# Delta-rule attention and feed-forward block: row statistics and norm on ScalarE and GpSimd, dense matmuls spread anew, instruction stream of each span padded

### Which function is being tuned?

```python
# x: (2, 4096, 512) f32; 16 heads of 32; feed-forward width 1536
xn = (x - mean(x)) / sqrt(var(x) + 1e-5)                  # per row of 512
q, k, v = heads(xn @ Wq), heads(xn @ Wk), heads(silu(xn @ Wv))
q, k = l2norm(q) * 32 ** -0.5, l2norm(k)
beta = sigmoid(xn @ Wb)
for t in range(4096):                                     # per batch and head
    delta = (v[t] - k[t] @ S) * beta[t]
    S = S + outer(k[t], delta)
    o[t] = q[t] @ S
o = o * rsqrt(mean(o * o) + 1e-5) * o_norm_weight
gate = silu((xn @ fp8(gate_w)) * gate_scale)
up = (xn @ fp8(up_w)) * up_scale
out = x + o @ Wo + ((gate * up) @ fp8(down_w)) * down_scale
```

### What does the change do?

- Sums of the next rows and of their squared distances from the mean come from ScalarE (8 passes with an accumulated output, between the gate tiles 5 to 8); GpSimd makes variance, inverse root and the shift; ScalarE applies the norm, one tile at a time, between its copies in the inverse stage. VectorE's statistics, their aggregation and its norm are gone, and 8 fewer of its instructions are counted in a span.
- Behind each inverse pair stand 10 dense matmuls instead of 8, and in a step of the chain 6 and 7 instead of 7 and 7: 4 x 10 + 8 x 13 = 144, as 4 x 8 + 8 x 14 before.
- Feed-forward tiles 10 and 11 are fused, and their low parts and the high parts of the next rows made, at other places of the chain.
- In every span but the first TensorE's instruction stream is padded, after the ninth half of gate and up, to slot 249 of 256, with at most 15 empty instructions.

```diff
--- before
+++ after
@@ -29,12 +29,12 @@
 DENSE, XT_FIRST = 45, 4
-HIGH_AT, LOW_AT = {1: (0, 1), 3: (2, 3)}, {2: 0, 3: 1, 4: 2, 5: 3}
-SQUARE_AT = {3: (0, 1), 4: (2, 3)}
+HIGH_AT, LOW_AT = {0: 0, 1: 1, 2: 2, 3: 3}, {1: 0, 2: 1, 3: 2, 4: 3}
+SQUARE_AT = {2: 0, 3: 1, 5: 2, 6: 3}
 TILED = 32
 DONE_UW, DONE_CHAIN = 8, 16
-V_STEPS, P_STEPS = 87, 23
+V_STEPS, P_STEPS = 79, 25
@@ -47,7 +47,7 @@
 EARLY_HALVES, EARLY_FUSED = 18, 8
 VK_FIRST = 32
 VK_AT = {ic: range(VK_FIRST + 4 * ic, VK_FIRST + 4 * ic + 4) for ic in range(8)}
-APPLY_LATE = {0: 0, 2: 1}
+SUM_AT, SPREAD_AT = {5: (0, 1), 6: (2, 3)}, {7: (0, 1), 8: (2, 3)}
 Q_SUM_AT, Q_SUM_FIRST = {3: 0}, {4: 1, 6: 2, 7: 3}
 DOWN_FIRST, DOWN_AT = {3: 0, 5: 1}, {6: 2, 7: 3}
 NEWTONS = 3
@@ -58,7 +58,7 @@
 LEAST, STEP_UP = 1.5 * 2.0 ** 14, 2.0 ** 20
 FUSE_FIRST_AT = {22: 0, 27: 1, 32: 2, 36: 3, 41: 4, 46: 5, 52: 6, 58: 7}
 DOWN_PIECE_AT = {14: 2, 18: 3}
-V_SKIPPED, P_SKIPPED, V_CLOSING = 3, 11, 8
+V_SKIPPED, P_SKIPPED, P_CLOSING = 3, 11, 2
 def gate_up_job(half):
@@ -71,7 +71,8 @@
     return job % 4 if job < JOB_DN + 3 else JOB_DN % 4
-FILL_UW, FILL_CHAIN = 8, 7
+FETCH_SLOTS, SPAN_SLOT, PADDING = 256, 249, 15
+FILL_UW, FILL_CHAIN = 10, (6, 7)
 def fill_uw(pair):
@@ -81,7 +82,7 @@
 def fill_at(c, half):
-    return 4 * FILL_UW + (2 * c + half) * FILL_CHAIN
+    return 4 * FILL_UW + c * sum(FILL_CHAIN) + half * FILL_CHAIN[0]
 def dense_order():
@@ -152,6 +153,7 @@
         mv = sb("mv", [P, TILES, 2])
         var_e = sb("var_e", [P, TILES])
         rstd = sb("rstd", [P, TILES])
+        x_sum, x_spread, n_mean, shift = (stats[:, :, i] for i in range(4))
         ident = sb("ident", [P, P])
         causal = sb("causal", [P, CHUNK])
@@ -194,6 +196,7 @@
         fused = [fuse[:, ic % 4, :] if ic // 4 != 1 else qt[:, :, :].rearrange("p n t -> p (n t)")[:, (ic - 4) * TOK:(ic - 3) * TOK] for ic in range(IC)]
         x_parts = mt[:, :].bitcast(F16).rearrange("p (j a d) -> p j a d", j=TILES, a=2)
+        unused = bt[:, :, :].rearrange("p n t -> p (n t)")
         kq_flat = kq[:, :, :, :].rearrange("p n a t -> p (n a t)")
         o_wide = qt[:, :, :].rearrange("p n t -> p (n t)")
         o_half = o_wide.bitcast(F16)
@@ -265,6 +268,7 @@
         on_ready, ohi_ready, olo_ready = sem("on_ready"), sem("ohi_ready"), sem("olo_ready")
         v_step, p_step = sem("v_step"), sem("p_step")
         q_out = sem("q_out")
+        x_summed, x_centred, x_squared = sem("x_summed"), sem("x_centred"), sem("x_squared")
         low_half, high_half = slice(0, P // 2), slice(P // 2, P)
         def parts_of(b):
@@ -506,6 +510,8 @@
                             project_out(j, take(JOB_WO[j]))
                     for half in range(EARLY_HALVES):
                         gate_up(half)
+                        if half == 8 and not opening:
+                            pe.addr_align(FETCH_SLOTS, offset=SPAN_SLOT, max_nops=PADDING)
                     def down(j, first, end):
@@ -570,7 +576,7 @@
                                 last = pairs(T[2 * (c % 2) + b][:, 128 * m:128 * m + 64], state[:, b, m, :, :].rearrange("p e d -> p (e d)"),
                                              kq_flat[:, 64 * pc:64 * pc + 64], b == 1)
                         last.then_inc(tiled_done, 1)
-                        fill(fill_at(c, 0), FILL_CHAIN)
+                        fill(fill_at(c, 0), FILL_CHAIN[0])
                         pe.wait_ge(r_ready, since(STEPS, c + 1))
                         pe.nop(nofuse=True)
@@ -580,7 +586,7 @@
                                 last = quads(T[2 * (c % 2) + b][:, 128 * m + 64:128 * m + 128], vt[:, pc, :],
                                              kpv[:, 0:2, pc * DH:(pc + 1) * DH], b == 1)
                         last.then_inc(tiled_done, 1)
-                        fill(fill_at(c, 1), FILL_CHAIN)
+                        fill(fill_at(c, 1), FILL_CHAIN[1])
             all_spans()
@@ -746,6 +752,31 @@
                             last = nc.scalar.activation(vt[to, 8 * g:8 * g + 8, :], made[src, :, 1, :], ACT.Copy)
                         last.then_inc(u_ready, 1)
+                    def sum_rows(j):
+
+                        act.wait_ge(x_loaded[j // 2], since(16, 32))
+                        act.wait_ge(x_summed, since(TILES, j))
+                        nc.scalar.activation(unused, xs[:, 1 - par, j, :], ACT.Copy, accum_out=x_sum[:, j:j + 1]).then_inc(x_summed, 1)
+
+                    def spread_of_rows(j):
+
+                        if j == 0:
+                            act.wait_ge(x_summed, since(TILES, TILES))
+                            nc.scalar.activation(n_mean, x_sum, ACT.Copy, scale=-1.0 / DM).then_inc(x_centred, 1)
+                        act.wait_ge(x_centred, since(1, 1))
+                        act.wait_ge(x_squared, since(TILES, j))
+                        nc.scalar.activation(unused, xs[:, 1 - par, j, :], ACT.Square, bias=n_mean[:, j:j + 1],
+                                             accum_out=x_spread[:, j:j + 1]).then_inc(x_squared, 1)
+
+                    def norm_rows(j):
+
+                        if closing:
+                            return
+                        act.wait_ge(rstd_ready, since(1, 2))
+                        act.wait_ge(tt_ready, since(2, 2))
+                        nc.scalar.activation(xn[:, j], xs[:, 1 - par, j, :], ACT.Identity, bias=shift[:, j:j + 1],
+                                             scale=rstd[:, j:j + 1]).then_inc(xn_ready, 1)
+
                     act.wait_ge(k_norm_ready, since(1, 1))
                     act.wait_ge(v_ready, since(MS, MS))
                     for n in range(VK_FIRST):
@@ -756,6 +787,10 @@
                             high_part(ic - 1)
                         for n in VK_AT.get(ic, ()):
                             scaled = values_by_k(n)
+                        for j in () if closing else SUM_AT.get(ic, ()):
+                            sum_rows(j)
+                        for j in () if closing else SPREAD_AT.get(ic, ()):
+                            spread_of_rows(j)
                         if opening and ic >= 3:
                             act.wait_ge(wd_rounded, PIECES - GU_PIECES)
                             for row in (2 * ic - 6, 2 * ic - 5):
@@ -763,29 +798,33 @@
                             if row == IC - 1:
                                 ins.then_inc(wd_ready, 1)
                     scaled.then_inc(vk_ready, 1)
-                    for g in range(4):
-                        copy_u(g)
+                    copy_u(0)
+                    copy_u(1)
                     silu_gate(9)
+                    norm_rows(0)
+                    copy_u(2)
+                    copy_u(3)
+                    silu_gate(10)
                     high_part(8)
+                    norm_rows(1)
                     copy_u(4)
                     copy_u(5)
                     high_part(9)
+                    norm_rows(2)
                     copy_u(6)
                     copy_u(7)
-                    silu_gate(10)
+                    silu_gate(11)
+                    norm_rows(3)
                     if not opening:
                         act.wait_ge(olo_ready, since(1))
                     act.wait_ge(flo_ready, since(IC, EARLY_FUSED))
                     for c in range(STEPS):
-                        for m in SQUARE_AT.get(c, ()):
-                            square_q(m)
-                        if c == 0:
-                            high_part(10)
-                        if c == 1:
-                            silu_gate(11)
-                        if c == 2:
-                            high_part(11)
-                        for j in () if closing else HIGH_AT.get(c, ()):
+                        if c in SQUARE_AT:
+                            square_q(SQUARE_AT[c])
+                        if c < 2:
+                            high_part(10 + c)
+                        if c in HIGH_AT and not closing:
+                            j = HIGH_AT[c]
                             act.wait_ge(xn_ready, since(TILES, TILES + j + 1))
                             nc.scalar.activation(x_parts[:, j, 0], xn[:, j], ACT.Copy).then_inc(x_high, 1)
                         act.wait_ge(ds_read, since(STEPS, c + 1))
@@ -894,12 +933,15 @@
                     after_last()
                     nc.gpsimd.tensor_tensor(rk[:, :], rk[:, :], ssk[:, :], ALU.mult).then_inc(k_norm_ready, 1)
-                    assert steps[0] == P_STEPS - (P_SKIPPED if opening else 0), steps
-
-                    for b in () if closing else range(BATCH):
-                        two = slice(2 * b, 2 * b + 2)
-                        pool.wait_ge(var_ready, since(BATCH, b + 2))
-                        nc.gpsimd.tensor_tensor(rstd[:, two], var_e[:, two], neg_half[:, two], ALU.pow).then_inc(rstd_ready, 1)
+                    if not closing:
+                        pool.wait_ge(x_squared, since(TILES, TILES))
+                        step(nc.gpsimd.tensor_scalar(var_e[:, :], x_spread, 1.0 / DM, LN_EPS, ALU.mult, ALU.add))
```

(64 more changed lines are left out.)

### What does the profiler show before the change?

One profiled execution on the slowest core, in us unless ns is written; L12 is line 12 of the kernel. 1 busy time (PEld: TensorE's weight loads), 2 busy tenths in 40 slices (PEclk: granted clock), 3 DMA queues, 4 the chain that ended last, 5 costly groups with the idle time before them and its releaser, 6 DMA issues.

```text
span 2286.6 us, 82010 instructions
## 1 busy us (share of the span) xinstructions
PE 2122.0 (93%) x36464; PEld 1089.5 (48%) x36592; DVE 1947.2 (85%) x3591; ACT 987.0 (43%) x2525; POOL 267.4 (12%) x519
## 2 busy tenths in 40 slices
PE   2889999999999999999999999999999999999996
PEld 1445454554545455454544545445444444445453
DVE  8988989889898988888878888887888878898886
ACT  4652534435353443535335353342534425354442
POOL 2101011020101102011010101101011020110200
PEclk9999999999999999999999999999999999999998
DMA  7001111001111100111100111001111001111000
GB/s 262 20 3 21 38 21 39 17 7 39 21 38 21 39 12 12 39 21 38 21 11 30 21 38 21 29 12 21 38 22 39 7 16 38 21 38 22 11 12 20
DMA packets 89951, 68.47 MB, mean 30 GB/s; under 512 B 68480, under 2 KB 68480, under 8 KB 89600
## 3 DMA queue, kind: packets, MB, share of 16 engines
q1 hardware_dynamic: 88880, 63.20, 9.7%
q10 hardware_dynamic: 720, 0.03, 0.0%
HBM read 30.72 MB, written 16.78 MB: 21 GB/s over the span
## 4 chain that ended last, share of the span: by engine, by line
PE 84%; DVE 10%; issue 4%; DMA 1%; ACT 0%; SPq 0%; DVEq 0%
PE D L456 25%; PE D L446 23%; PE D L519 13%; PE T L371 12%; PE D L387 7%; PE T L363 4%; DVE state L1386 1%; DVE f_lo L1218 1%; DVE stats L917 1%; DMA qt<-in_L_attn_Wq_dram 1%; DVE outer_v L1232 1%; DVE outer_p L1382 1%; DVE at L1239 1%; DVE at L920 0%; DVE kq L1254 0%
## 5 line engine op out<-in xcount | busy, mean ns | idle before, releaser
L456 PE MATMUL D<-xt,wgu 128*128 128x512 f16 x3072 | 689.4, 380 | 15.9 <-ACT sg L739 6.7
L446 PE MATMUL D<-xt,w_hi 128*128 128x512 f16 x1664 | 493.5, 383 | 26.0 <-DVE w_lo L1004 24.1
L456 PEld LDWEIGHTS D<-xt,wgu 128*128 128x128 f16 x3072 | 291.0, 98 | 365.0 <-issue 10.6
L519 PE MATMUL D<-wd,f_hi 128*128 128x512 bf16 x752 | 286.1, 380 | 17.8 <-issue 15.4
L446 PE MATMUL D<-xt,w_lo 128*128 128x512 f16 x768 | 294.5, 384 | 0.2 <-issue 0.2
L1232 DVE TENSOR_TENSOR outer_v<-mt,at 128x62 f32<-128x62 f32 (+15 forms) x496 | 260.2, 525 | 13.6
L1239 DVE TENSOR_TENSOR at<-at,outer_v 128x62 f32<-128x62 f32 (+15 forms) x496 | 260.9, 526 | 11.8
L446 PEld LDWEIGHTS D<-xt,w_hi 128*128 128x128 f16 x1664 | 160.1, 99 | 217.7 <-issue 33.9
L794 ACT ACTIVATE qt<-T 64x128 f32<-64x128 f32 (+1 forms) x384 | 104.7, 273 | 355.9 <-DVE outer_p L1382 352.9
L519 PE MATMUL D<-wd,f_lo 128*128 128x512 bf16 x656 | 248.6, 379 | 0.8
L729 ACT ACTIVATE kpv<-kpv,rk 128x32 f32<-128x32 f32 x1024 | 231.1, 308 | 35.1 <-DVE kpv L1096 35.1
(11 more groups left out here) (175 smaller groups left out, 2783.1 us busy)
## 6 DMA issues: line engine op xcount, KB each, us to landing
xs<-_attn_hidden_states_dram SPq DMA_DIRECT2D x32, 512.0 KB, 3.4
out_dram<-xs SPq DMA_DIRECT2D x32, 512.0 KB, 3.0
fuse<-in_L_ffn_gate_w_dram SPq DMA_DIRECT2D x2, 768.0 KB, 9.0
xs<-in_L_ffn_up_w_dram SPq DMA_DIRECT2D x2, 768.0 KB, 9.0
f_hi<-in_L_ffn_down_w_dram SPq DMA_DIRECT2D x2, 768.0 KB, 10.4
f_lo<-in_L_ffn_down_w_dram SPq DMA_DIRECT2D x2, 768.0 KB, 12.0
kpv<-in_L_attn_Wk_dram SPq DMA_DIRECT2D x1, 1024.0 KB, 11.5
qt<-in_L_attn_Wq_dram SPq DMA_DIRECT2D x1, 1024.0 KB, 13.7
```

The lines of the kernel that those rows point to most:

```text
L446: last = nc.tensor.matmul(D[bank][:, :], w[:, k, cols], xp[:, k, :], start=n == 0, stop=n == len(products) - 1)
L456: last = nc.tensor.matmul(D[bank][:, :], wgu[:, n // 2, c:c + P], (xt_hi, xt_lo)[n % 2][:, n // 2, :], start=n == 0, stop=n == 2 * KT_ - 1)
L519: last = nc.tensor.matmul(D[bank][:, :], (f_hi, f_lo)[n % 2][:, ic, j * P:(j + 1) * P], wd[:, ic, :], start=n == 0, stop=n == 2 * IC - 1)
```

### What were the times without the change?

| | |
|---|---|
| time, median of 3 runs | 2281.74 us (2281.3 to 2287.86) |
| profiled execution | 2288.38 us, span 2286.6 us, mean granted clock of TensorE 0.992 |
| TensorE matmuls | 2122.0 us busy, 93% of the span |
| VectorE | 1947.2 us busy, 85% |
| ScalarE | 987.0 us busy, 43% |
| GpSimd | 267.4 us busy, 12% |
| chain that ended last | TensorE 84%, VectorE 10%, issue 4%, DMA 1% |
| instruction queue of the DMA | 288 packets, 4.72 MB |

### What was predicted before the run?

The prediction took TensorE's pace as the bound, about 139.5 us a span, with only its idle time able to shrink. 2281.7 - 15.5 (hand-over) - 4.5 (padding) = 2261.7 us; it forecast 2262 us, range 2243 to 2277.

### What happened to the run time?

The edit saved 2.5% of the run time.

The changed kernel takes 2224.68 us (2224.23 to 2224.86 in 4 runs), the kernel before, timed beside it, 2281.52 us: a ratio of 0.9746, 95% interval 0.9727 to 0.9766. That is 56.8 us less, where 2262 with a range of 2243 to 2277 was forecast: the right direction and nearly three times the size.

The account below looks back on a forecast made before the run.

Parts of the forecast that it names:

- the one that put 4.5 us on the padding: Instruction-fetch stalls among TensorE's 32x32 products, about 2 us a span: fixing their place saves an estimated 0.3, 4.5 in all.
- The bad place: Fixed packet place in each span: if bad, stalls of 4 us instead of 2 cost 30 us, giving 2296; slower 0.07.
- Statistics off VectorE: Hand-over from inverse pairs to chain: a 0.65 us low part replaces 1.25 us of row statistics, 0.60 us less.
- Ten, six and seven: Hand-over to the chain: ten dense matmuls instead of eight cover 0.43 us more of TensorE's 1.23 us wait.
- six matmuls cover 1.30: Chain step: its values are ready 0.97 us after the state products, and six dense matmuls cover 1.30 us.
- ScalarE has the room: Gate tiles: ScalarE idles 1.40 us every 3.45 us and gets at most two passes of about 0.69 us there.
- The sum: Whole kernel: 15.5 us from the hand-over over 15 spans and 4.5 us from padding, 2281.7 to 2261.7 us.

### Why the prediction missed: the padding was worth 32 to 41 us, not 4.5

**The main cause.** The forecast's step that failed is the one that put 4.5 us on the padding. Of the 56.8 us that the change saves, 32 to 41 come from this padding of TensorE's instruction stream. With the padding alone the kernel took 2242.98 us, a ratio of 0.9819 to the kernel before (41 us of 2281.5); the change without its padding took 2260.01 us, 35 us more than with it by the medians and 32 by the ratios (0.9887 and 0.9746). TensorE's instructions arrive in packets of 256 (73,056 matmuls and weight loads in 288 packets of 16.4 KB). A span of the kernel before is a little short of 18 packets, so the border moved: a packet that started 62.7 us into the second span started 64.2 us into the third, 1.5 us later, some 14 instructions at two for each dense matmul of 0.217 us. From the eighth span on the packets started at other places beside the groups of 128 small matmuls, and TensorE stopped inside or right behind those groups. Such a group uses up 256 instructions in 1.4 us, while at every issue stall of 0.7 us and more TensorE resumed 2.2 to 2.9 us after a packet's start. That it waits for the instructions in this packet is read from these times and from the runs that moved the border; how far ahead the fetch runs, they don't show. Each stall was 0.3 to 2.2 us, and spans 8 to 15 took 139.3 us instead of 135.1. After the change every span has its packets at the place of the good second span (62.8 to 63.5 us into it), and no projection stage takes longer than 38.87 us.

**The stalls were sized by their mean.** The forecast took the total of TensorE's stalls among its 32x32 products, 28.0 us in 35 waits, divided it by the number of spans, called that 2 us in a span, and guessed that 0.3 us of it would go. The mean hid the shape: spans 2 to 7 had at most 0.7 us of them in the inverse stage and none in the projection stage, spans 8 to 14 had 3.1 to 5.2 us over both, with those of the dense matmuls right behind the small ones. Had the forecast compared spans, it would have seen that the kernel already ran six spans without the stalls among the k and q products, and that fixing the place there is worth 34 us by the kernel's own rows. The total of the stalls was also too small a bound. The dense matmuls behind such groups had 5.6 and 2.2 us of issue waits in lines of their own, which it did not count. And the 43 dense matmuls behind a 2.17 us stall took 11.01 us instead of 9.39, at a granted clock of 0.50 for about 3 us, which no wait counts.

**The bad place was a real risk.** The forecast's way to lose time was a fixed place that is a bad one, at 30 us of cost. The change padded to slot 121 instead of 249 took 2276.33 us, 51.7 us more. The mechanism was right, but its price was not. The forecast set the bad place against the stalls that drift, 4 us in a span instead of 2, and came to 2296 us. Slot 121 had 3.1 us of stalls in a span (28.4 and 14.7 us over 14 spans), cost 16 us against the same kernel without padding (2260.01 us), and still left the kernel 0.3 per cent faster than before. The forecast put almost nothing, 0.3 us in a span, on the other side: a place at which the stalls are nearly gone.

**Statistics off VectorE.** The forecast counted 0.60 us in a span, 9 us, for the reads that stand earlier in the inverse stage. With the padding and the new spread of the dense matmuls in place, moving statistics and norm to ScalarE and GpSimd took the kernel from 2240.43 to 2224.68 us, 15.7 us or 1.05 in a span. The forecast looked at the inverse stage alone; by stages, this move saved 0.25 us in the inverse stage (16.12 to 15.87) and 0.82 in the chain (37.78 to 36.96). There VectorE had also applied the norm, 0.54 us for each of four tiles, between results that TensorE waits for. TensorE's waits for the state went from 11.1 to 9.0 us. Its waits for a step's values were 4.1 us before the move; in the changed kernel's trace none is long enough to be listed, but its two variants, without padding and at slot 121, show 2.6 and 2.8 us. Some 3 us of the 15.7 are stalls for instructions and no gain of the move: before it, five chains waited 0.6 to 0.9 us for issue at the state products (3.7 us in all) and took 38.1 to 38.5 us where the other nine took 37.3 to 37.8; after it, one did (0.6 us). The high and low parts of the next rows and the squares of q changed places with this move, so what the places alone give is not separated.

**Ten, six and seven.** The forecast counted 0.43 us in a span, 6 us, for two more matmuls over the last wait. Padding and spread together took 2240.43 us against 2242.98 for the padding alone, which is not a difference that the runs can tell from none (ratios 0.9807 and 0.9819, intervals of about 0.5 per cent). The wait for the last copy did fall, from 18.4 to 11.5 us, but most of it came back in the chain: with VectorE still busy with the norm, six matmuls do not always cover a step's values (17 waits, 4.1 us), and the waits for the state rose from 7.9 to 11.1 us. The forecast read that a step's values are ready 0.97 us after the state products and that six matmuls cover 1.30; that came from one step, in which VectorE had nothing else ahead of them.

**ScalarE has the room.** The forecast gave it two passes of about 0.69 us at a gate tile. The timeline of the changed kernel (start us, us, engine, line, [idle before]) shows them dearer, and the stage's end on ScalarE:

```profile
1204.11 0.72 ACT L768 ACTIVATE bt<-xs,stats 128x512 f32<-128x512 f32 x1
...
1204.74 0.19 ACT L768 ACTIVATION_READ_ACCUMULATOR bt<-xs,stats 128x1 f32 x1
...
1217.17 0.69 ACT L745 ACTIVATE sg<-D,gs 128x512 f32<-128x512 f32 x1 [2.57 <-PE D L460]
...
1222.82 0.81 PE L367 MATMUL T<-kq,state 64*64 64x64 f32 x32 [0.60 <-ACT kpv L752]
```

A pass with a sum is 0.72 us and 0.19 more to read the sum, so two of them come to 1.8 us and exceed the 1.40 us of idle time at a tile. It costs nothing at those tiles: TensorE's waits for a gate tile of ScalarE are 6.4 us in the whole run, 6.7 before. What is left of the wait before the chain, 0.60 us here instead of 1.23, is in part ScalarE's own: its gate tile 10 waits 2.57 us for TensorE, and a high part and a norm pass of 0.63 and 0.80 us then stand ahead of the last copies. Three of these run in a row (1.15 us), where in the kernel before one of the three, 0.38 us, was done earlier.

**The sum.** Without the padding the forecast's terms come to 15.5 us; the measured ones to 2.5 and 15.7, 18.2 us. That this lies near 15.5 is partly luck: the spread came out under its 6 us and the move of the statistics above its 9. The large miss is in one term, the padding: 4.5 us forecast, 38.5 us by the medians (2281.5 to 2243.0). The parts do not simply add up: without the padding the same new order of work saved 24.4 us (2284.43 to 2260.01) and not 18.2. The stalls for issue among the 32x32 products were 21.3 us there against 28.0 in the kernel before; whether that is the whole difference is not shown.

### What carries over to other kernels?

When an engine runs a long unrolled stream, look at its stalls span by span, not by their mean: equal work that takes 135 us in some spans and 139 in others has a cause that drifts, and the good spans show what it is worth to pin it. Where stretches of very short instructions (here 256 in 1.4 us) stand between long ones, padding each repetition to a whole number of instruction blocks, at a border position that a measurement has found good, can be worth more than moving work. Two positions were tried here: one was worth 35 us over no padding, the other cost 16. Moving filler work over a wait gave nothing measurable here while VectorE, whose results TensorE waits for next, still had the statistics and the norm to do; unloading VectorE without moving the filler work was not run.

### What did the runs show of the hardware?

- Instruction packets of 16.4 KB took 0.9 to 1.9 us each, 1.1 in the median, and a stalled TensorE resumed 2.2 to 2.9 us after such a packet's start. The Trainium skill, Runtime: NRT & Kernel Launch, section Instruction fetch mechanics, calls the cost of crossing a 16 KiB boundary "mostly hidden". The traces agree for dense stretches and for slot 249, and disagree for slot 121, which took 2276.33 us instead of 2224.68; the measurement decides.
- A stall of about 2 us among small matmuls can be followed by a stretch at the lower clock level: granted clock 0.50 for about 3 us behind the 2.17 us stall, worth 1.6 us more on 43 matmuls. It did not follow every stall: the kernel before had stalls of 1.2 us and more in eight spans and three such stretches among them.
- An accumulated sum on ScalarE is an instruction of its own in the trace, 0.19 us behind a pass of 0.72 us over 512 columns.
